# Six adjacency products on one core: ScalarE normalises the input, GpSimd makes the low part of the first operand, the weights are loaded later

### What is the reference?

```python
h = jnp.maximum(_layernorm(x), 0.0)
x = x + jax.nn.relu(adj @ (h @ W) + b)                       # layer 0: 1 product
h = jnp.maximum(_layernorm(x), 0.0)
h1 = jax.nn.relu(jnp.matmul(adj, h @ W1) + b1)
x = x + jax.nn.relu(jnp.matmul(adj, h1 @ W2) + b2)           # layer 1: 2 products
h = jnp.maximum(_layernorm(x), 0.0)
t1 = adj @ h
t2 = 2.0 * (adj @ t1) - h
x = x + h @ k[0] + t1 @ k[1] + t2 @ k[2] + bias              # layer 2: 2 products
h = jnp.maximum(_layernorm(x), 0.0)
x = x + (adj @ h) / jnp.sum(adj, -1, keepdims=True) @ W3     # layer 3: 1 product
```

### What was edited?

For the eight pieces of the input only, VectorE computes the reciprocal of the root and a shift (`scale`); ScalarE normalises with four activations of 128 columns (scale and bias per partition, relu included), and GpSimd makes `g_low`. Weights and biases are loaded on the queue of the blocks, behind the 13th block. The scheduler gets new costs and due times (among them, later input pieces are due only 24 us ahead of their use), so the order of all engines' work can differ.

```diff
@@ scheduler @@
 FOLLOW = {
-    START: [("stats", "DVE", 1120, None), *NORM[1:]],
+    START: [("stats", "DVE", 880, None), *NORM[1:3], ("scale", "DVE", 320, "deviation"),
+            ("normalize", "ACT", 1540, "scale"), NORM[4], ("pool_low", "POOL", 1850, "high")],
...
-QUARTER, LOAD, HIGH, LOW, SAVE, DEGREE, DEGREE_LOAD, LATENCY = 681, 3050, 1920, 2290, 590, 1260, 1525, 150
+QUARTER, LOAD, HIGH, LOW, SAVE, DEGREE, DEGREE_LOAD, LATENCY = 681, 2800, 1920, 2290, 590, 1260, 1400, 150
...
-        return 4 * QUARTER * i * 1.06
+        return 10000 + 4 * QUARTER * i * 1.05
...
+    work(("small", 0, 0), "DMA", 2000, {("load", 12, 0)}, 0)
+    work(("combine", 0, 0), "DVE", 510, {("small", 0, 0)}, 80000)
...
-            work(("x", r, 0), "DMA", 800, {("x", ENDED[n - 1][1], 0) if n else None}, 4000 * n - 20000)
+            work(("x", r, 0), "DMA", 800, {("x", ENDED[n - 1][1], 0) if n else None}, step_due(first_use[0, r]) - 24000 if n else 0)
...
-            goal = step_due(first_use[p + 1, r])
+            goal = step_due(first_use[p + 1, r]) - (8000 if p == START else 0)
@@ sync engine @@
+            def load_small(_, __):
+                sp.dma_start(w[:], weights).then_inc(small_loaded, 16)
+                sp.dma_start(b[:], biases).then_inc(small_loaded, 16)
@@ GpSimd @@
+            def low(p, r):
+                pool.wait_ge(g_high_ready, PLACE["ACT"]["high", p, r])
+                nc.gpsimd.tensor_tensor(columns(g_low[0], r), u[:, parity(p, r), :],
+                                        columns(g_high[0], r).bitcast(F32), ALU.subtract).then_inc(first_g_ready, 1)
...
+            for _, step, p, r in ORDER["POOL"]:
+                low(p, r)
@@ ScalarE @@
-            act.dma_start(w[:], weights).then_inc(small_loaded, 16)
-            act.dma_start(b[:], biases).then_inc(small_loaded, 16)
...
+            def normalize(p, r):
+                k = parity(p, r)
+                act.wait_ge(scaled, PLACE["DVE"]["scale", p, r])
+                if PLACE["ACT"]["normalize", p, r] > 2:
+                    act.wait_ge(first_g_ready, PLACE["ACT"]["normalize", p, r] - 2)
+                for s in range(KT):
+                    step = nc.scalar.activation(subs(u[:, k, :])[:, s, :], subs(columns(x, r))[:, s, :], ACT.Relu,
+                                                bias=shift[:, k, s:s + 1], scale=rstd[:, k, s:s + 1])
+                step.then_inc(x_normalized, 1)
@@ VectorE @@
+            def scale(p, r):
+                k = parity(p, r)
+                dve.wait_ge(std_ready, PLACE["ACT"]["deviation", p, r])
+                nc.vector.reciprocal(rstd[:, k, :], std[:, k, :]).then_inc(rstd_ready, 1)
+                dve.wait_ge(rstd_ready, PLACE["DVE"]["scale", p, r])
+                nc.vector.scalar_tensor_tensor(shift[:, k, :], moments[:, k, :, 0], -1.0, rstd[:, k, :],
+                                               ALU.mult, ALU.mult).then_inc(scaled, 1)
@@ TensorE @@
-                if g_count(p, c) > g_seen:
+                if p == 0 and PLACE["POOL"]["pool_low", START, c] > first_g_seen:
+                    first_g_seen = PLACE["POOL"]["pool_low", START, c]
+                    pe.wait_ge(first_g_ready, first_g_seen)
+                elif p and g_count(p, c) > g_seen:
```

More of the change, by code:

```diff
@@ L111 @@
 PARTIAL = {(p, r) for p, r, kind in GROUPS if kind == "n"}
-NORM = [("stats", "DVE", 1120, "residual"), ("aggregate", "DVE", 630, "stats"), ("deviation", "ACT", 290, "aggregate"),
-        ("normalize", "DVE", 1550, "deviation"), ("high", "ACT", 620, "normalize"), ("low", "DVE", 690, "high")]
+NORM = [("stats", "DVE", 880, "residual"), ("aggregate", "DVE", 400, "stats"), ("deviation", "ACT", 290, "aggregate"),
+        ("normalize", "DVE", 1300, "deviation"), ("high", "ACT", 620, "normalize"), ("low", "DVE", 690, "high")]
 FRONT = [("evacuate", "ANY", 690, None), ("post", "PE", 900, "evacuate")]
@@ L126 @@
         ("low", "DVE", 690, "high"), ("post", "PE", 900, "transpose"), ("add", "DVE", 690, "post")],
-    4: FRONT + [("add", "DVE", 690, "post"), ("stats", "DVE", 1120, "add"), *NORM[1:]],
+    4: FRONT + [("add", "DVE", 690, "post"), ("stats", "DVE", 880, "add"), *NORM[1:]],
     5: FRONT + [("divide", "DVE", 1380, "post")],
 }
-QUARTER, LOAD, HIGH, LOW, SAVE, DEGREE, DEGREE_LOAD, LATENCY = 681, 3050, 1920, 2290, 590, 1260, 1525, 150
+QUARTER, LOAD, HIGH, LOW, SAVE, DEGREE, DEGREE_LOAD, LATENCY = 681, 2800, 1920, 2290, 590, 1260, 1400, 150
 SHARED = {"z": {"post", "post_kept"}, "turned": {"transpose"}}
@@ L158, in engine_orders @@
                     before.add(("save" if kind == "n" else "evacuate", q, row))
-                before |= {("split_low", l, 0), ("low", p - 1, c)}
+                before |= {("split_low", l, 0), ("low" if p else "pool_low", p - 1, c)}
             work(("tile", i, k), "PE", QUARTER, before, step_due(i) + k * QUARTER)
@@ L204, in engine_orders @@
                 q, row = ENDED[n - 2]
-                before.add(("low", q, row))
+                before.add(("pool_low" if q == START else "low", q, row))
                 if q == 2:
@@ L224, in engine_orders @@
     came = {}
-    free = {"PE": 0.0, "ACT": 0.0, "DVE": 0.0, "DMA": 0.0}
+    free = {"PE": 0.0, "ACT": 0.0, "DVE": 0.0, "POOL": 0.0, "DMA": 0.0}
     held = {"z": None, "turned": None}
@@ L234, in engine_orders @@
                 continue
-            start = max(free[e], when + (0 if step in ("tile", "load", "x", "degree_load") else LATENCY))
+            start = max(free[e], when + (0 if step in ("tile", "load", "x", "small", "degree_load") else LATENCY))
             rank = (start, -1 if e == "PE" and step != "tile" else due[key])
@@ L301, in build @@
         rstd = sbuf("rstd", [P, 2, KT])
+        shift = sbuf("shift", [P, 2, KT])
         degrees = sbuf("degrees", [P, TILES, DEGREE_PARTS])
@@ L334, in build @@
         rstd_ready = semaphore("rstd_ready")
+        scaled = semaphore("scaled")
+        x_normalized = semaphore("x_normalized")
         normalized = semaphore("normalized")
@@ L337, in build @@
         g_ready = semaphore("g_ready")
+        first_g_ready = semaphore("first_g_ready")
         kept_ready = semaphore("kept_ready")
@@ L442, in load_rows @@
                                  row_loaded[d % DEGREE_SLOTS], 16)
-            steps = dict(load=load, x=load_x, degree_load=load_rows)
+            def load_small(_, __):
+                sp.dma_start(w[:], weights).then_inc(small_loaded, 16)
+                sp.dma_start(b[:], biases).then_inc(small_loaded, 16)
+            steps = dict(load=load, x=load_x, small=load_small, degree_load=load_rows)
             for _, step, p, r in ORDER["DMA"]:
@@ L509, in high @@
                 else:
-                    act.wait_ge(normalized, PLACE["DVE"]["normalize", p, r])
+                    if p == START:
+                        act.wait_ge(x_normalized, PLACE["ACT"]["normalize", p, r])
+                    else:
+                        act.wait_ge(normalized, PLACE["DVE"]["normalize", p, r])
                     step = nc.scalar.activation(out, u[:, parity(p, r), :], ACT.Relu)
@@ L520, in _ @@
             steps = dict(split_high=split_high, degree=degree, evacuate=evacuate, save=save,
-                         deviation=deviation, high=high, keep=keep)
+                         deviation=deviation, normalize=normalize, high=high, keep=keep)
             for _, step, p, r in ORDER["ACT"]:
@@ L527, in _, with combine @@
             nc.vector.memset(eps[:], EPS).then_inc(constants_made, 1)
-            def combine_weights():
+            def combine(_, __):
                 dve.wait_ge(small_loaded, 32)
@@ L589, in normalize @@
                 nc.vector.reciprocal(rstd[:, k, :], std[:, k, :]).then_inc(rstd_ready, 1)
+                if p == 0:
+                    dve.wait_ge(first_g_ready, BLOCKS)
                 if p == 2 and (last := before(p, r)) and last[0] == 2:
                     dve.wait_ge(transposed, PLACE["PE"]["transpose", *last])
-                dve.wait_ge(rstd_ready, PLACE["DVE"]["normalize", p, r])
+                dve.wait_ge(rstd_ready, BLOCKS + PLACE["DVE"]["normalize", p, r])
                 for s in range(KT):
@@ L635, in divide @@
                 step.then_inc(out_ready, 1)
-            steps = dict(split_low=split_low, evacuate=evacuate, bias=bias, residual=residual, add=add,
-                         stats=stats_of, aggregate=aggregate, normalize=normalize, low=low,
+            steps = dict(split_low=split_low, combine=combine, evacuate=evacuate, bias=bias, residual=residual, add=add,
+                         stats=stats_of, aggregate=aggregate, scale=scale, normalize=normalize, low=low,
                          add_kept=add_kept, divide=divide)
-            for n, (_, step, p, r) in enumerate(ORDER["DVE"]):
-                if n == 24:
-                    combine_weights()
+            for _, step, p, r in ORDER["DVE"]:
                 steps[step](p, r)
@@ L685, in _ @@
             follow = list(ORDER["PE"])
-            g_seen = 0
```

(1 more changed line is left out.)

### What did one profiled run look like?

How to read it: one execution, slowest core, us unless ns; L and a number is a source line. 1 busy time by engine, 2 the same in 40 slices (tenths; PEclk the granted TensorE clock), 3 DMA queues, 4 the chain that set the end, 5 groups by cost and what they waited for, 6 DMA issues and landing times.

```text
span 1134.7 us, 12638 instructions
## 1 busy us (share of the span) xinstructions
PE 1109.1 (98%) x5120; PEld 921.1 (81%) x5120; DVE 732.6 (65%) x847; ACT 665.2 (59%) x638; POOL 0.7 (0%) x6
## 2 busy tenths in 40 slices
PE   4999999999999999999999999999999999999998
PEld 3777888888888888888888888888878888888886
DVE  7999775655665544777666475544547666549985
ACT  5775544443766575676676566666665344437663
POOL 0000000000000000000000000000000000000000
PEclk9999999999999999999999999999999999999999
DMA  9999565654998899878989887889986656548896
GB/s 373 367 369 351 215 226 199 224 219 152 357 392 309 305 333 330 329 265 308 337 315 334 293 331 290 313 319 322 330 296 239 244 193 215 202 170 326 323 358 216
DMA packets 56217, 328.70 MB, mean 290 GB/s; under 512 B 6240, under 2 KB 6240, under 8 KB 24928
## 3 DMA queue, kind: packets, MB, share of 16 engines
q1 hardware_dynamic: 55872, 327.18, 78.6%
q10 hardware_dynamic: 288, 0.72, 0.2%
HBM read 325.78 MB, written 2.10 MB: 289 GB/s over the span
## 4 chain that ended last, share of the span: by engine, by line
PE 84%; DVE 7%; DMA 5%; ACT 2%; issue 1%; SPq 0%; DVEq 0%; ACTq 0%
PE acc L705 26%; PE acc L709 26%; PE acc L706 26%; DVE a_low L537 5%; PE z L672 4%; DMA adj_row<-adj_rows 3%; DMA raw<-adj_blocks 2%; ACT a_high L472 1%; DVE u L594 1%; PE turned L663 1%; PE z L680 1%; ACT adj_row L479 0%; DVE g_low L606 0%; DVE stats L577 0%; ACT y L486 0%
## 5 line engine op out<-in xcount | busy, mean ns | idle before, releaser
L537 DVE TENSOR_TENSOR a_low<-raw,a_high 128x2048 fp32r<-128x2048 f32 x244 | 556.7, 2288 | 294.5 <-ACT a_high L472 294.3
L472 ACT ACTIVATE a_high<-raw 128x2048 fp32r<-128x2048 f32 x244 | 467.1, 1915 | 317.7 <-PE acc L709 273.2
L705 PE MATMUL acc<-a_high,g_high 128*128 128x512 f32 x1536 | 605.2, 394 | 17.6 <-DVE g_low L606 17.6
L709 PE MATMUL acc<-a_low,g_high 128*128 128x512 f32 x1536 | 599.3, 390 | 0.6 <-DVE a_low L537 0.6
L706 PE MATMUL acc<-a_high,g_low 128*128 128x512 f32 x1536 | 598.6, 390 | 0.0
L705 PEld LDWEIGHTS acc<-a_high,g_high 128*128 128x128 f32 x1536 | 289.0, 188 | 75.8 <-DVE g_low L606 18.6
L709 PEld LDWEIGHTS acc<-a_low,g_high 128*128 128x128 f32 x1536 | 288.7, 188 | 63.6 <-DVE a_low L537 3.2
L706 PEld LDWEIGHTS acc<-a_high,g_low 128*128 128x128 f32 x1536 | 289.1, 188 | 57.7
L479 ACT ACTIVATE adj_row<-adj_row 128x1024 f32<-128x1024 f32 x128 | 134.6, 1052 | 59.1 <-DMA adj_row<-adj_rows 58.2
L672 PEld LDWEIGHTS z<-w,y 128*128 128x128 f32 x384 | 49.8, 191 | 6.9 <-ACT y L486 3.2
L672 PE MATMUL z<-w,y 128*128 128x128 f32 x384 | 51.0, 276 | 1.5 <-ACT y L486 1.4
(11 more groups left out here) (30 smaller groups left out, 111.7 us busy)
## 6 DMA issues: line engine op xcount, KB each, us to landing
raw<-adj_blocks SPq DMA_DIRECT2D x244, 1024.0 KB, 6.5
adj_row<-adj_rows SPq DMA_DIRECT2D x128, 512.0 KB, 5.7
x<-x_t SPq DMA_DIRECT2D x8, 256.0 KB, 7.9
out_t<-x SPq DMA_DIRECT2D x8, 256.0 KB, 6.7
w<-weights ACTq DMA_DIRECT2D x1, 448.0 KB, 4.5
b<-biases ACTq DMA_DIRECT2D x1, 256.0 KB, 5.8
```

Source lines behind the costliest of these rows:

```text
L472: nc.scalar.activation(a_high[:, l % SPLIT_SLOTS, :], raw[:, l % RAW_SLOTS, :], ACT.Copy).then_inc(high_split, 1)
L537: nc.vector.tensor_tensor(a_low[:, l % SPLIT_SLOTS, :], raw[:, l % RAW_SLOTS, :], a_high[:, l % SPLIT_SLOTS, :].bitcast(F32), ALU.subtract ...
L705: nc.tensor.matmul(out, g_high[p % 2][:, g_at], high, start=first and k == 0, stop=False)
L709: step = nc.tensor.matmul(out, g_high[p % 2][:, g_at], low, start=False, stop=last and k == KT - 1)
```

### How fast was the old version?

| | before |
|---|---|
| median of 3 runs | 1139.15 us (1137.54 to 1141.23) |
| profiled execution, its own time | 1136.48 us |
| its span in the profile | 1134.7 us |
| PE (TensorE) busy | 1109.1 us (98%) |
| DVE (VectorE) busy | 732.6 us (65%) |
| ACT (ScalarE) busy | 665.2 us (59%) |
| POOL (GpSimd) busy | 0.7 us |
| `a_low` L537 on DVE | 244 of 2288 ns |
| `a_high` L472 on ACT | 244 of 1915 ns |
| from memory and to it, mean | 290 GB/s |

### What did the forecast say?

TensorE was taken to bound the kernel; 2 to 2.7 us at the start plus 1 to 1.5 us of waits up to 90 us made 3.7 us in sum, so 1135.4 us, range 1131.8 to 1138.9.

### Faster or slower?

The kernel now needs 0.93% more time.

| | before | after |
|---|---|---|
| median | 1139.91 us, 6 runs (1136.62 to 1141.23) | 1149.99 us, 6 runs (1146.99 to 1152.98) |
| ratio, 95% interval | | 1.0093 (1.007 to 1.0116) |
| profiled execution, its own time | 1136.48 us | 1151.21 us |
| its span in the profile | 1134.7 us | 1149.4 us |

The kernel became slower by 0.93%, about 10 us. In the two profiled executions the spans differ by 14.7 us.

A forecast was written before the change was run, and what follows sets the result against it.

The forecast's parts named there:

- what the first 90 us give back: Whole kernel: the end can only move by what the first 90 us give back, some 18 us at most.
- The gain at the start: First matmuls: TensorE's first two products start earlier, the third at about 13.3 instead of 16 us; 2 to 2.7 us won.
- The block was to land near 7.5 us: Start: first adjacency block lands near 7.5 instead of 10.12 us, with 0.70 MB and 0.25 MB moved behind it, 2.6 us.
- ScalarE was to round the operand before it split the block: Start: ScalarE normalises (1.3 us), rounds the first operand, then splits the block from about 9 us; splits end near 13.3 us.
- GpSimd's subtraction was held to be hidden: Start: GpSimd makes the low part beside the block's high and low split (1.91 and 2.29 us), which end near 13.3 us.
- ScalarE's normalising, about 11 us: Input blocks: ScalarE, in order, gets about 11 us of normalising between its splits; part of the case for a slower kernel.
- The waits between 17 and 90 us: 17 to 90 us: VectorE loses some 13 us of work, removing most of TensorE's 2.6 us of waits; 1 to 1.5 us counted.
- the supply: First 90 us, against the gain: blocks plus input want about 410 GB/s, while transfers ran at 362 to 415 GB/s.
- The way to the other side: Start: ScalarE's normalising and GpSimd's late or slowing subtraction starve TensorE; near 1143 us; slower by over 0.3% given 0.10.

### Why was the prediction wrong?

The forecast was 1135.4 us, a gain of some 4 us; measured were 1149.99 us.

**Main cause.** The time went to ScalarE's waits for rows of the matrix, which it sums for the last layer's divisor, behind 150 us, far from the new work. The change lowered two costs in the scheduler, LOAD (3050 to 2800 ns) and DEGREE_LOAD (1525 to 1400 ns). For a block of 1 MB the new cost means 374 GB/s and the old one 344; between 300 and 750 us, where most sums stand, the core moved 312 to 336 GB/s in stretches of 150 us before and after. With quicker simulated transfers the scheduler put the sums earlier on ScalarE: the last one stands behind the 168th block split instead of the 180th. The real rows could not follow. There are two slots for them, so a row is loaded only when the sum two places ahead has ended, and it then took 6.0 us at the median to land (5.7 before). ScalarE waited 111.7 us for rows instead of 58.2, and the copies and splits behind the sums came late for TensorE. With these two costs put back alone, the changed kernel took 1139.63 us, 0.9998 of the kernel before. With them alone in the kernel before, it took 1159.18 us, 1.017 of it. With all orders of the changed kernel but sums that read a constant instead of the rows, it took 1135.77 us, 0.9959 of the kernel before.

**The step that failed.** "So the end can only move by what the first 90 us give back, some 18 us at the very most." The prediction put the new order behind the start at nothing: it treated the rest of the kernel as untouched, because no instruction there is new. But the order of all engines' work comes from one simulation, and the change altered its inputs for the whole program. Between 150 and 1050 us TensorE's idle time went from 2.8 to 10.9 us.

**The gain at the start, 2 to 2.7 us, was mis-sized: 0.3 us.** Three terms were off. The block was to land near 7.5 us because 0.95 MB left its way; it landed at 9.3 us, 0.8 us earlier than before instead of 2.6. It was issued 0.5 us earlier and took 7.6 us to land instead of 8.0; two more blocks were now issued right behind it. ScalarE was to round the operand before it split the block; it split first, although the operand was normalised at 7.7 us and ScalarE stood idle for 1.58 us before the block landed, and the rounding came at 11.13 us. And GpSimd's subtraction was held to be hidden; it started beside VectorE's split, was done only 1.12 us after it, took 2.84 us and ended last, at 14.7 us, where TensorE started. The Trainium skill (GPSIMD Engine Reference, section 3.1, Elementwise) has an addition of two tensors of 2048 elements take 1.96 times as long on GpSimd as on VectorE. The median here, 2.88 us against 0.68 us on VectorE (in a form that also takes a maximum), is 4.2 times as much and contains the wait for VectorE's split; the one subtraction that met only the last 0.23 us of a split took 1.39 us, 2.0 times as much, and with it the trace agrees.

**ScalarE's normalising, about 11 us, took 13.2 us** (four activations of 481 ns overlapping to 1.65 us, eight times). The Trainium skill (ScalarE: Activation LUTs, What ACT_TABLE_LOAD costs) gives 186 ns and 0.833 ns per element with fixed scale and bias, and 93 ns more for each operand read per partition; for 128 elements and two such operands that makes an estimate of 479 ns, and the trace agrees.

**The waits between 17 and 90 us** were to give back 1 to 1.5 us. The two later waits for the low part, 2.6 us, did go. In their place TensorE waited 3.2 us in eight pieces for the split of blocks, which took the whole gain. It was not the supply, which the prediction named against itself: between 17 and 110 us ScalarE's waits for blocks fell from 22.0 to 12.3 us. In the trace the eight waits follow from GpSimd's subtractions, which held up VectorE's next instruction with two tensors read, and from ScalarE's normalising ahead of its splits. No run separates the two.

**The way to the other side** was the right sign, but not the cause of the loss. It had ScalarE's normalising between its splits, and a GpSimd subtraction that is late or slows VectorE, starve TensorE at the start, and ended at 1143 us. Both did happen, and cost the 3.2 us just named, about what the first 90 us had given back (2.6 us of waits, 0.3 us at the first matmul). With all that work in place and the old transfer costs the kernel took 1139.63 us, no longer than before, so the 10 us are not from there.

**What stays open.** Which of the two transfer costs weighs more was not tried. The kernel with sums that wait for no row is 4.7 us quicker than the kernel before, whose own sums wait 58.2 us for rows. In the trace of the kernel before, all 2.8 us for which TensorE waits between 150 and 1050 us are for copies right behind a sum whose row was late (by 3.5 to 4.6 us); that the 4.7 us come from there was not tested. And the kernel whose sums wait for no row also frees its row slots sooner, so ScalarE's own wait and the queue's wait for a free slot were not taken apart.

### What carries over to other kernels?

If the program's order comes from a simulation, its cost table is part of the kernel: a cost set closer to a transfer's best rate moves work all over the program, and on engines that work in order an optimistic cost is paid by whatever stands behind the waiting instruction. Ask also what a cost stands for: here the load of a row counted as 1.4 us, while the row landed 6.0 us after its issue, and there were only two slots to cover the difference. Read a changed constant as a change of every stage, and compare each engine's waits by stage, not only where new code stands. Work that nobody needs soon, like these sums, belongs late enough that its data has surely landed; that is the advice that follows, and no run here tried a longer cost.

### What did the runs show of the hardware?

- TensorE's clock after one wait: after 2.41 us of waiting, from 656.6 to 659.05 us, the granted clock was 0.57 from 660 to 664 us, with 13 matmuls against 19 in the next 4 us, and 1.00 from 664 us on. Behind the waits of 0.99 us (to 364.92 us) and 1.05 us (to 460.10 us) it stayed at 1.00.
- GpSimd and VectorE held each other up where both read two tensors. In all eight cases of the kernel after GpSimd's subtraction of 128 x 512 started during a split of VectorE, ended 1.12 to 1.16 us after it and took 2.84 to 2.89 us; the one that met only a split's last 0.23 us, in the kernel with the two costs put back, took 1.39 us. Four shifts and four splits of VectorE that started while GpSimd was at work ended 0.02 and 2.15 us after GpSimd: 1.02 to 1.05 us instead of 0.16, and 2.47 to 3.27 us instead of 2.29. The reciprocals that started in the same time, with one tensor read, took 0.17 us as elsewhere. The mean of all 244 splits (2300 ns against 2288 before) hides this, as it concerns four of them.
- 128 x 1024 summed by ScalarE took 1042 ns at the median from one-byte elements, and 1050 (before) and 1059 ns (after) from four-byte ones.
